# Routed weights loaded in three pieces, their splits reordered, and the key rows of the second attention loaded in another grouping

**Profiler page.** One profiled execution on the slowest core, in us unless ns is written; L12 is line 12 of the kernel. 1 busy time (PEld: TensorE's weight loads), 2 busy tenths in 40 slices (PEclk: granted clock), 3 DMA queues, 4 the chain that ended last, 5 costly groups with the idle time before them and its releaser, 6 DMA issues.

```text
span 1881.8 us, 34308 instructions
## 1 busy us (share of the span) xinstructions
PE 1676.1 (89%) x13867; PEld 1064.2 (57%) x13867; DVE 1074.5 (57%) x1902; ACT 715.3 (38%) x1126; POOL 335.4 (18%) x330
## 2 busy tenths in 40 slices
PE   1989999999899999999999758787878899999999
PEld 1446666666564777764555434444443565777764
DVE  4645555555556777744646325444443667777755
ACT  2432111221242667652213314444432422666631
POOL 0011111110231222210401101111100502222244
PEclk9989999999899999999999988999899999999999
DMA  5010111110212777751320242221101122777734
GB/s 199 1 48 17 48 33 33 33 47 2 90 39 108 274 297 279 277 188 60 101 66 23 65 104 72 63 67 55 57 23 48 74 96 85 293 292 277 273 115 141
DMA packets 72731, 209.99 MB, mean 112 GB/s; under 512 B 16281, under 2 KB 38361, under 8 KB 66457
## 3 DMA queue, kind: packets, MB, share of 16 engines
q1 hardware_dynamic: 48880, 158.25, 24.0%
q0 software_dynamic: 9280, 30.42, 5.2%
q10 hardware_dynamic: 14448, 19.55, 3.2%
HBM read 173.05 MB, written 30.51 MB: 108 GB/s over the span
## 4 chain that ended last, share of the span: by engine, by line
PE 68%; DVE 9%; ACT 8%; issue 8%; DMA 4%; ACTq 2%; SPq 1%; POOL 0%; DVEq 0%
PE psum L1954 42%; PE psum L2191 6%; PE psum L2381 4%; ACT work L1060 3%; PE psum L2326 3%; PE psum L2077 3%; DMA work<-in_w_expert 3%; PE psum L2062 2%; PE psum L2365 2%; PE psum L2236 2%; DVE big L1791 1%; DVE work L1862 1%; DVE work L1769 1%; DMA work<-in_ctxT 1%; PE psum L2088 1%
## 5 line engine op out<-in xcount | busy, mean ns | idle before, releaser
L1954 PE MATMUL psum<-big,work 128*128 128x256 f16 (+3 forms) x2880 | 261.3, 252 | 9.2 <-DVE big L1775 8.8
L1954 PEld LDWEIGHTS psum<-big,work 128*128 128x128 f16 (+1 forms) x2880 | 241.0, 106 | 37.1 <-issue 13.7
L1954 PE MATMUL psum<-nT_hi,work 128*128 128x400 f16 (+1 forms) x1088 | 209.9, 335 | 0.4 <-issue 0.4
L1954 PE MATMUL psum<-work,wproj 128*128 128x361 f16 x960 | 172.9, 340 | 6.5 <-issue 5.3
L1954 PE MATMUL psum<-wproj,work 128*128 128x512 f16 (+3 forms) x1152 | 163.2, 301 | 16.2 <-DVE wproj L1849 16.2
L1862 DVE TENSOR_REDUCE work<-psum 100x2 f32<-100x722 f32 x128 | 113.0, 904 | 100.7 <-PE psum L2326 99.4
L2191 PE MATMUL psum<-work,big 128*128 128x512 f16 (+3 forms) x663 | 149.4, 384 | 5.2 <-DVE x L1742 4.5
L1954 PEld LDWEIGHTS psum<-nT_hi,work 128*128 128x128 f16 (+1 forms) x1088 | 109.6, 101 | 76.2 <-issue 3.4
L2236 PE MATMUL psum<-work,big 128*128 128x512 f16 (+1 forms) x576 | 134.4, 379 | 19.9 <-DVE big L1784 19.8
L1954 PEld LDWEIGHTS psum<-work,wproj 128*128 128x128 f16 x960 | 98.4, 104 | 74.8 <-issue 14.5
L1954 PEld LDWEIGHTS psum<-wproj,work 128*128 128x128 f16 (+1 forms) x1152 | 96.1, 109 | 77.7 <-DVE wproj L1849 16.9
(11 more groups left out here) (222 smaller groups left out, 2599.9 us busy)
## 6 DMA issues: line engine op xcount, KB each, us to landing
wproj<-in_w_expert SPq DMA_DIRECT2D x20, 2176.0 KB, 8.3
work<-in_w_expert SPq DMA_DIRECT2D x20, 2176.0 KB, 9.0
work<-in_ctxT SPq DMA_DIRECT2D x32, 722.0 KB, 4.1
ys_d<-big ACTq DMA_DIRECT2D x24, 512.0 KB, 3.2
xn_d<-norm SPq DMA_DIRECT2D x26, 256.0 KB, 2.0
big<-in_w_attn SPq DMA_DIRECT2D x6, 1024.0 KB, 12.7
ys_d<-big ACTq DMA_DIRECT2D x16, 256.0 KB, 4.1
work<-kall_d SPq DMA_DIRECT2D x16, 200.2 KB
```

What stands on the lines that cost most here:

```text
L1954: ins = nc.tensor.matmul(dst, stationary(sh, k), moving(mh, k), start=n == 0, stop=n == total - 1)
```

**Old kernel.**

- time, median of 3 runs: 1884.06 us (1883.1 to 1885.45)
- the profiled execution: 1883.68 us, span 1881.8 us
- mean granted TensorE clock: 0.962
- TensorE matmul busy: 1676.1 us, 89%
- VectorE busy: 1074.5 us, 57%
- ScalarE busy: 715.3 us, 38%
- VectorE's split of one piece of weights (128 x 1408), mean: 1669 ns
- DMA engines' busy share in the first stage of routed tiles, 700 to 750 us: 0.78
- DMA queue q1 (SyncE's loads): 158.25 MB, 24.0% of 16 engines

**Task.**

```python
# layer 1 attention: 16 query heads of 32, 4 key groups
Q = (query @ Wq).reshape(b, q_len, G, Hpg, dh)
K = (key @ Wk).reshape(b, kv_len, G, dh)
V = (value @ Wv).reshape(b, kv_len, G, dh)
Q = Q / math.sqrt(dh)
scores = jnp.einsum('bqghd,bkgd->bghqk', Q, K)
scores = scores + m * rel[None, None, None]
scores = jnp.where(mask[:, None, None, None, :], scores, neg)
w = jax.nn.softmax(scores, axis=-1)
out = jnp.einsum('bghqk,bkgd->bqghd', w, V)
...
# both layers, feed-forward (layer 0 alike, with a gated shared part)
probs = jax.nn.softmax(x @ router_w.T, axis=-1)
topk_w, topk_idx = jax.lax.top_k(probs, 2)
topk_w = topk_w / jnp.sum(topk_w, axis=-1, keepdims=True)
...
out = jax.nn.silu(x @ gw) * (x @ uw) @ dw      # per expert
moe_out = acc + ce[:, None] * out
shared = jax.nn.silu(x @ s_gate_w + s_gate_b) * (x @ s_up_w + s_up_b) @ s_down_w + s_down_b
```

**Modification.** The load of a tile's weights becomes three loads with a semaphore each; piece n waits only until piece n of the tile two before is split. In a wide tile that is followed by a narrow one, the first piece of the next wide tile is split at the end, and no longer inside the narrow tile; VectorE's split of piece 1 in wide tiles goes behind the third unit and the rows. In attention 1, the high part is also stored into rows 0 to 31 of `kall_d` by a DMA of its own, the seven constant rows of a batch are loaded by one DMA before the wait for the stores, and the 96 key rows by one DMA behind it; the seven constant query rows are loaded row by row. Semaphore counts follow.

```diff
         gathered = [sem(f"gathered{i}") for i in range(2)]
         y_gathered = [sem(f"y_gathered{i}") for i in range(4)]
         y_used = sem("y_used")
-        gw_loaded = [sem(f"gw_loaded{i}") for i in range(2)]
+        gw_loaded = [[sem(f"gw_loaded{i}{n}") for n in range(len(PIECE))] for i in range(2)]
         gw_hi, gw_split = sem("gw_hi"), sem("gw_split")
         gsil_ready, gh_ready, gh_hi, gh_split = sem("gsil_ready"), sem("gh_ready"), sem("gh_hi"), sem("gh_split")
         xg_hi = [sem(f"xg_hi{q}") for q in range(HALVES)]
...
 
                 def load(i, par, at, wait=True):
                     e = sp.value_load(expert_u[0:1, bass.ds(at, 1)], min_val=0, max_val=E - 1)
-                    if wait:
-
-                        sp.wait_ge(gw_split, (i - 1) * len(PIECE) + layer * NTILE * len(PIECE))
-                    sp.dma_start(wstage[par], a[f"w_expert{layer}"][bass.ds(e, 1)].rearrange("o p n -> (o p) n")).then_inc(gw_loaded[par], 16)
+                    for n, (p0, p1) in enumerate(PIECE):
+                        if wait:
+
+                            sp.wait_ge(gw_split, (i - 2) * len(PIECE) + (layer * NTILE * len(PIECE) + n + 1))
+                        sp.dma_start(wstage[par][:, p0:p1], a[f"w_expert{layer}"][bass.ds(e, 1)].rearrange("o p n -> (o p) n")[:, p0:p1]).then_inc(gw_loaded[par][n], 16)
 
                 load(0, 0, 0, False)
                 sp.wait_ge(first_split, 3 * (layer + 1))
...
                 def keys1(b):
                     sp.wait_ge(k_low, b + 1)
                     sp.dma_start(kall_d[b, KLO:AT_MASK].rearrange("(x c) n -> x (c n)", x=2).rearrange("x (p s) -> p x s", s=SK), kst[b % 2]).then_inc(k_stored, 16)
+                    sp.dma_start(kall_d[b, KHI:KLO].rearrange("c (g s) -> (c g) s", g=NG), kst[b % 2][:, 1, :]).then_inc(k_stored, 16)
                     if b >= N_KEPT:
                         sp.wait_ge(s_full, (b - N_KEPT + 1) * NG)
-                    sp.wait_ge(k_stored, 16 * (b + 1))
-                    sp.dma_start(k1[b % N_KEPT][KLO:AUG, :, 0:SK], kall_d[b, KLO:AUG].rearrange("r (g s) -> r g s", g=NG)).then_inc(k_loaded[b % N_KEPT], 16)
-                    sp.dma_start(k1[b % N_KEPT][KHI:KHI + HD, :, 0:SK], kall_d[b, KHI2:AT_MASK].rearrange("r (g s) -> r g s", g=NG)).then_inc(k_loaded[b % N_KEPT], 16)
+                    sp.dma_start(k1[b % N_KEPT][AT_MASK:AUG, :, 0:SK], kall_d[b, AT_MASK:AUG].rearrange("r (g s) -> r g s", g=NG)).then_inc(k_loaded[b % N_KEPT], 16)
+                    sp.wait_ge(k_stored, 32 * (b + 1))
+                    sp.dma_start(k1[b % N_KEPT][KHI:AT_MASK, :, 0:SK], kall_d[b, KHI:AT_MASK].rearrange("r (g s) -> r g s", g=NG)).then_inc(k_loaded[b % N_KEPT], 16)
 
                 def maxima(b):
                     sp.wait_ge(m_low, b + 1)
...
                 sp.wait_ge(const_set, N_SET)
                 plan["blk", 0, NBLK[0] - 1].written(sp, f"d{TT - 1}")
                 sp.wait_ge(stage_used, 7)
-                sp.dma_start(Q1[AT_MASK:AUG], qaug_d.rearrange("r (h t) -> r h t", h=NH)).then_inc(aug_loaded, 16)
+                for r in range(AUG - AT_MASK):
+                    sp.dma_start(Q1[AT_MASK + r:AT_MASK + r + 1], qaug_d[r:r + 1].rearrange("r (h t) -> r h t", h=NH)).then_inc(aug_loaded, 16)
                 keys1(0)
                 context1(2)
                 queries1(0)
...
                         if not following:
                             split_hi(1, 1, n)
                             return
-                        if n == 0:
-                            act.wait_ge(gw_loaded[1 - par], j * 16 + 16 * (1 + par + NTILE // 2 * layer))
+                        act.wait_ge(gw_loaded[1 - par][n], j * 16 + 16 * (1 + par + NTILE // 2 * layer))
                         piece_hi(par, 1 - par, n)
 
                     if p is None:
                         unit_silu(0)
-                        following_hi(0)
                         unit_silu(1)
                         unit_hi(0)
                         unit_silu(2)
...
                         rows_hi(i + 1, after)
                         following_hi(1)
                     else:
+                        act.wait_ge(gw_loaded[par][2], j * 16 + 16 * (1 + NTILE // 2 * layer))
                         piece_hi(1 - par, par, 2)
                         following_hi(0)
                         unit_silu(0)
...
                             rows_hi(i + 1, after)
                         if after is None or not following:
                             following_hi(2)
+                        if after is None:
+                            act.wait_ge(gw_loaded[par][0], j * 16 + 16 * (2 + NTILE // 2 * layer))
+                            piece_hi(1 - par, par, 0)
                     for q, pl, name, n in halves(layer, "y", i, p):
                         pl.written(act, name, n)
                         if q == 0 and (not isinstance(i, int) or i >= 2):
...
                         act.dma_start(ys_d[bass.ds(p * SLOTS, SLOTS), :].rearrange("(q p) d -> p q d", p=P), y[par]).then_inc(y_stored[par], 16)
 
                 units(0, 0)
-                act.wait_ge(gw_loaded[0], 16 + 16 * (NTILE // 2) * layer)
                 for n in range(2):
+                    act.wait_ge(gw_loaded[0][n], 16 + 16 * (NTILE // 2) * layer)
                     piece_hi(1, 0, n)
                 rows_hi(0, 0)
                 in_tiles(act, tile)
...
                 def keys1(b):
                     act.wait_ge(k_full, b + 1)
                     if b >= 2:
-                        act.wait_ge(k_stored, 16 * (b - 1))
+                        act.wait_ge(k_stored, 32 * (b - 1))
                     nc.scalar.activation(kst[b % 2][:, 1, :], psum[:, (5, 5, 3)[min(b, 2)], 0:SK], ACT.Copy, scale=1.0 / WS).then_inc(k_hi, 1)
 
                 def values1(b):
...
 
                     if p is None:
                         unit_up(0)
-                        following_low(0)
                         unit_up(1)
                         unit_low(0)
                         unit_up(2)
...
                         unit_up(1)
                         unit_low(0)
                         unit_low(1)
-                        following_low(1)
                         unit_up(2)
                         unit_low(2)
                         if following:
                             rows_low(i + 1, after)
+                        following_low(1)
                         if after is None or not following:
                             following_low(2)
+                        if after is None:
+                            piece_low(i + 2, 1 - par, par, 0)
 
                 units(0, 0)
                 slots_done()
...
                     if n == 0:
                         plan["blk", 0, NBLK[0] - 1].free_after(pe, "d12")
                         pe.wait_ge(k_low, 2)
-                        pe.wait_ge(aug_loaded, 16)
+                        pe.wait_ge(aug_loaded, 16 * (AUG - AT_MASK))
                         return
                     if n == 1:
                         plan["blk", 0, NBLK[0] - 1].free_after(pe, "d11")
```

**Forecast.** TensorE, busy 89% of the span, was taken to end the run, so only its idle time could go. 1884 - 40 (steady key waits) - 18 (attention start) - 22 (routed tiles) = 1804 us, range 1784 to 1832.

**Outcome.** Change in run time: -6.0%.

The changed kernel takes 1769.81 us (median of 4 runs, 1767.04 to 1778.28) where the kernel before took 1883.58 us: a ratio of 0.9403, interval 0.9375 to 0.9431. The forecast was 1804 us, with 1784 us as its lower end. The profiled execution of the changed kernel took 1778.28 us, the longest of the four, so its trace shows some 8 us less gain than the median. Its mean granted TensorE clock was 0.974; in the others it was 0.978 to 0.980.

A forecast was written before the change was run, and what follows sets the result against it.

The forecast's parts named there:

- The mechanism of the slow load: Second attention: 71 key rows do not spread over 16 DMA engines, so one load blocks SyncE's queue for 7.39 us.
- The rival, the number of small pieces: Key loads, from the follow-up runs: number of pieces holds the queue, 6 to 8 us, time 1884 us; no chance given.
- The idle time in the attention: Second attention: 40 of 45.5 us of TensorE's key waits go, and 18 of 24.3 us at the stage's start.
- The clock: Second attention: clock regained after the removed gaps is a few us, left out of the sum against new waits.
- new waits for the row maxima: Second attention: new waits, given no size of their own, set against the few us of regained clock.
- The routed tiles: Routed tiles, both stages: 22 of 28.6 us of TensorE's waits for low parts of units and rows go.
- the two moved splits and the early loads: Routed tiles: both splits move behind the rows, earlier piecewise loads bring the extra piece in time; together 22 us.
- The feared contention of three loads per tile: Routed tiles: 1 us new wait in each of 40 tiles, with slow 96-row loads about 1900 us; slower 0.03.

**Why the direction was right and the size was not.**

**The main cause.** In each of 16 batches of the second attention, one load of 71 rows of keys crawled over about one DMA engine, at a share of 0.07. TensorE waited for it, 45.5 us in 13 batches. The load behind it held SyncE's queue for 7.4 us, and with it the context loads: at the start of the stage the next one was issued 11.0 us after the first store of keys, and 4.7 us after it with the 71 rows cut into 70 and 1. TensorE had two further waits there, of 16.2 and 8.1 us, which became 5.6 and 1.0 us, and 6.4 and 1.0 us with the 71 rows cut into 64 and 7 and nothing else changed. With that cut alone the kernel took 1798.06 us, a ratio of 0.9545: about 86 of the 114 us between 1883.58 and 1769.81 us. With the whole attention part of the change it took 1796.42 us, the same. The other 26 us come from the routed tiles.

**The mechanism of the slow load: right.** The forecast read it from a DMA share of 0.03 during the load, and said that 71 rows do not spread over the engines and that about half of one works. That window began before the data moved. The share was 0.01 from 1059.8 to 1061.8 us, and 0.07 from 1061.8 to 1063 us, which is one engine and not half of one. The rival, the number of small pieces, is out: cut into 70 rows and 1 row, with 280 pieces for 284 in the first load, the next load is held 0.6 us and the kernel takes 1805.07 us. That 71 rows do not spread and other row counts do, the traces show: the 71 rows moved at a share of 0.07, about 20 GB/s; the 70, 1 and 32 rows of a batch together at 0.43 to 0.67, up to 178 GB/s; the 96 rows of the changed kernel at 0.80, 159 GB/s (1149.2 to 1150.0 us). The forecast expected the keys to land some 7 us sooner. They landed about 13 us after the issue of the 71-row load before, and under 4 us after it with 70 rows and 1 row.

**The idle time in the attention: right in size.** 40 us were forecast for the steady batches and 18 us for the start. The trace shows 43.3 us of idle time, and 18.4 us of a shorter start.

**The clock: the step that failed.** The forecast began with "only its idle time can be removed", and wrote off the clock regained after the waits as a few us, left against new waits for the row maxima. Those waits grew by 1.5 us in the steady batches (9.7 to 11.2 us), and the clock was worth 18.9 us of busy time. Before, the granted clock fell to 0.50 around 11 of the 13 waits for keys and stayed there for 3 to 10 us. The key projections that run there took 508 ns each (median) instead of 318 ns. The 12 of one batch together took 3.83 us, where a batch at full clock took 2.03 us. The same 1541 to 1542 matmuls of the steady batches took 233.1 us busy before and 214.2 us after, at a mean granted clock of 0.91 and 0.97. With only the 71 rows cut it was 210.6 us at 0.99. The size of this term was in the trace before: 295.3 us at 0.91 lack 0.09 x 295.3 = 26.6 us of full clock, a third of the whole forecast gain of 80 us. After, 233.1 us at 0.97 lack 7.0 us, and the difference, 19.6 us, is close to the 18.9 us of busy time.

**The routed tiles: right in kind, mis-sized by 4 us.** 22 us were forecast, out of 28.6 us of TensorE's waits for low parts of units (19.8 us) and of rows (8.8 us). The waits for units went altogether, but those for rows only fell to 7.4 us. The tiles' part alone brought the kernel to 1857.71 us, a ratio of 0.986, 26 us. That is more than the 21.2 us of these waits. In the first layer's tiles, TensorE's busy time fell by 3.7 us at full clock besides, and why is not shown. The forecast treated the two moved splits and the early loads as one step. They are not equal: moving VectorE's split of piece 1 behind a wide tile's third unit and rows brought 1866.01 us alone, 19 us; the early loads alone brought 3 us (1879.86 us, ratio 0.9982). The feared contention of three loads per tile did not come: the DMA share rose from 0.78 to 0.87 between 700 and 750 us, and ScalarE's waits for the weights, 6.3 us before, are gone.

**The sum.** 1884 less 40, 18 and 22 made 1804. With the measured terms it is 1884 less 43, 18, 19 and 26, which is 1778 us, the time of the profiled execution (1778.28 us). The median lies 8 us lower still, and this is the clock again: the profiled execution had a mean granted clock of 0.974, the others 0.978 to 0.980. Over some 1770 us that is 7 to 11 us of full clock, an estimate that fits the 8 to 11 us between their times. The traces show where such a difference lies. The changed kernel's trace has two spells at half clock, of 7 and 9 us, in the last 25 us of the steady batches; the kernel with the attention part alone, at a mean of 0.980, has one of 3.5 us. The clock term of the median is thus some 27 us, an estimate from 18.9 and 8. Why one execution has the longer spells and another has not stays open.

**What to carry to other kernels.**

Where a load crawls, try another row count: 71 rows crawled here, and the same rows cut into 64 and 7, or into 70 and 1, did not. One extra DMA took 0.6 to 1.0 us of the queue here, where the load on about one engine held it for 7.4 us and took some 13 us to land. The harm shows on the load behind it, as an issue that takes microseconds, and as a DMA share of 0.07. When repeated waits of TensorE are to be removed, read the granted clock of the stretch as well as the idle time, and price the matmuls behind each wait at both clocks (here 3.83 and 2.03 us for 12 of them). In an interleaved pipeline, look for a long background operation just ahead of the last short one of a tile: moving it behind costs one line. Here it was a split of 1.67 us, and moving it brought 19 us.

**What the runs showed that was not expected.**

One row decides: a load of 71 rows held the next one for 7.1 to 8.4 us, and one of 70 rows with 1 row beside it for 0.6 us. With a wait of TensorE of 3.5 us on average in each batch of some 20 us, all or some of the key projections behind it ran at half clock in 10 of 12 batches, up to 1.8 us more for the 12 of a batch (3.83 for 2.03 us). And the pair of routed tiles, with its DMA engines already busy 78%, took three loads instead of one for each tile without a new wait on them.
